# Second attention: two heads' values in one block of 32 rows, and the way back in another PSUM bank

## The chip, the cores and the metric

The kernel runs on one core of a Trainium2 chip. Its engines work from queues of their own, each in order, and meet at semaphores: TensorE (PE in the profile, its weight loads PEld), VectorE (DVE), ScalarE (ACT), GpSimd (POOL) and SyncE (SP). The metric is device time in microseconds (us) of one execution; lower is better.

## The reference

```python
def attn_b(x, wq, w_down, wk_up, wv_up, wo):      # 16 heads of 8, T = 256
    q = (x @ wq).reshape(B, T, H, D)
    lat = x @ w_down
    k = (lat @ wk_up).reshape(B, T, H, D)
    v = (lat @ wv_up).reshape(B, T, H, D)
    q, k = _apply_rope(q, cos, sin), _apply_rope(k, cos, sin)
    scores = jnp.einsum('bhqd,bkhd->bhqk', q, k) * scale
    scores = jnp.where(allowed[None, None], scores, jnp.finfo(scores.dtype).min)   # pages of 32
    attn = jax.nn.softmax(scores, axis=-1)
    out = jnp.einsum('bhqk,bkhd->bqhd', attn, v).reshape(B, T, E)
    return out @ wo

x = x + attn_a(layernorm(x)); x = x + ffn(layernorm(x))     # x: 8 x 256 x 128
x = x + attn_b(layernorm(x)); x = x + ffn(layernorm(x))     # ffn: 8 experts, top 1
```

## The kernel before, in words

The whole model is one program. Token tiles of 128 stay in `x`; four stages follow each other: first attention, expert layer, second attention, expert layer. The change is in the second attention, which runs from about 238 to 400 us of the span.

The second attention is a pipeline of rounds, written out by hand for each engine as `b_round(b, p)`, with b from -1 to 8: rounds -1 and 0 are written out, rounds 1 to 4 are a hardware loop of two rounds per pass, rounds 5 to 8 are written out again and carry the router of the second expert layer between their steps. A round works on several batches at once: queries and latents of batch b+3 (`b_q`, `b_kv`), transposed queries and keys of b+1 (`b_tq`, `b_tk`) with their scores in query order for the row maxima (`b_scores`, four steps q), scores in key order and exponentials of batch b (`b_scoresT`, `b_exp`), products with the values (`b_values`, four steps q of four heads), and the finish of batch b-1. Flags of a round say which of these exist: c is batch b, l batch b-1, n batch b+1, nnn batch b+3.

PSUM is addressed by bank. `pb[0]` holds query and key transpositions, query projection and latent (`b_transpose`, `b_q`); `pb[2]` and `pb[3]` and a part of `S4` hold the scores whose maxima VectorE takes (`b_max`); the rest of `S4` holds the scores in key order. `pb[1]` holds everything on the way out of a batch:

- `b_values` writes each of its four heads to 32 partitions: 8 rows of results, one row of denominators (a column of ones in `Vb`) and 23 rows of zeros.
- ScalarE copies each of the four blocks to `OTb` (`b_outT`, semaphore `ot`).
- `b_natural` transposes one half of the tokens (u) of the four blocks back, VectorE divides by the denominators into `att` (`b_normal`), and both are done twice.
- TensorE transposes `att` (line 1633, called the way back below), VectorE copies it to `attT` (828), TensorE multiplies by `wo` (1648), and VectorE adds to `x` (837).

The maxima leave VectorE for GpSimd (`b_maxima`, semaphore `ms`), which splits them into three bf16 parts; TensorE transposes these as the last step of a round (1656), and ScalarE's copy `mT` feeds the next round's `b_scoresT`. VectorE also turns queries and keys (`b_turn_q` reads `pb[0]`, semaphore `turnq`; `b_turn_k`) and repeats split parts (`b_repeat`). ScalarE takes transposed queries and the second half of the keys out of `pb[0]` (`b_qT`, `b_kT`, semaphore `kTa`); the third step of `b_scores` waits for that second half.

## Time and profile before

| | us |
|---|---|
| median of three runs | 496.66 |
| lowest and highest of them | 492.86, 503.06 |
| the profiled execution | 485.88 |
| its span, first to last instruction | 484.1 |
| PE busy in it | 405.5 |
| DVE busy in it | 309.4 |

The profiled execution lies below all three timed runs. The chain of waits in the profile is followed back from the last instruction to whatever released each step, so an engine's share of it says how long the end depended on that engine.

### The profile page before, as it was taken

The page shows a single profiled execution, that of the slowest core. Times are in us where ns is not written, and L with a number is a line of the kernel's source. Part 1 is how long each engine was busy: PE and PEld are TensorE (multiplying, and loading weights), DVE is VectorE, ACT ScalarE, POOL GpSimd, SP SyncE. Part 2 cuts the span into 40 slices and gives each one's busy share as a digit, 9 for nine tenths or more (in the row PEclk, how much of TensorE's full clock was granted, in tenths as well). Part 3 has the DMA queues.
Part 4 walks back from the last instruction along what each step waited for, and adds up shares of the span by engine and source line. Part 5 has one row for each costly group of instructions (what it writes and reads, how often), then busy time and mean ns, then how long its engine had stood idle before and what let it go on. Part 6 is the DMA issues. An engine that isn't in the chain of part 4 may idle for free.

```text
span 484.1 us, 15664 instructions
## 1 busy us (share of the span) xinstructions
PE 405.5 (84%) x5266; PEld 316.0 (65%) x5267; DVE 309.4 (64%) x1125; ACT 230.9 (48%) x565; POOL 214.3 (44%) x312
## 2 busy tenths in 40 slices
PE   8998799998657999976658899999878889799980
PEld 7766588876446889963436555655555557698870
DVE  4776589888745454449575668578777646555543
ACT  2586556665403555301126656766746520255540
POOL 4443345565721344524555535734821533144440
PEclk9999999999868999988688999999999876899995
DMA  8899900000001212130000000000000000121116
GB/s 240 273 209 347 317 7 15 12 11 11 19 17 37 59 56 65 43 93 2 1 1 2 1 1 3 0 0 0 2 2 1 30 29 22 35 62 55 57 46 184
DMA packets 44500, 28.67 MB, mean 59 GB/s; under 512 B 7233, under 2 KB 40641, under 8 KB 44449
## 3 DMA queue, kind: packets, MB, share of 16 engines
q1 hardware_dynamic: 38256, 20.90, 15.5%
q0 software_dynamic: 2496, 5.13, 2.9%
q10 hardware_dynamic: 3696, 1.97, 1.4%
q8 instruction: 31, 0.51, 0.4%
q14 instruction: 21, 0.16, 0.1%
HBM read 12.83 MB, written 15.16 MB: 58 GB/s over the span
## 4 chain that ended last, share of the span: by engine, by line
PE 52%; DVE 21%; issue 9%; DMA 8%; ACT 4%; DVEq 2%; POOL 2%; SPq 0%; POOLq 0%; ACTq 0%
PE S L1438 6%; PE banks L1448 6%; PE S L1346 5%; PE banks L1305 5%; DVE nm L760 4%; PE banks L1322 3%; PE banks L1482 3%; DMA slots<-yo,token 3%; PE banks L1565 2%; DMA xg<-rows 2%; PE banks L1332 2%; DVE nm L767 2%; PE S L1278 2%; PE banks L1576 2%; DVE stat L438 2%
## 5 line engine op out<-in xcount | busy, mean ns | idle before, releaser
L919 ACT ACTIVATE E<-S,nmax 128x256 f32<-128x256 f32 x128 | 59.2, 478 | 40.2 <-DVE nmax L544 40.2
L1151 POOL DMA_INDIRECT slots<-yo,token x46 | 44.1, 958 | 72.9 <-DVE yo L700 71.5
L1014 ACT ACTIVATE E<-S 128x1536 f32<-128x1536 f32 x32 | 46.4, 1451 | 22.7 <-PE S L1541 22.6
L1110 POOL TENSOR_TENSOR vs<-Va,rden 128x512 f32<-128x512 f32 x32 | 33.3, 1039 | 52.5 <-DVE rden L579 50.5
L1438 PE MATMUL S<-xgT,W1s 128*128 128x128 f32 x368 | 51.3, 282 | 1.4 <-DVE xgT L686 1.3
L1448 PE MATMUL banks<-W,hT 128*128 x368 | 48.8, 276 | 0.2
L976 ACT ACTIVATE hT<-S,b 128x128 f32<-128x128 f32 x92 | 28.8, 364 | 41.2 <-PE S L1438 41.2
L1438 PEld LDWEIGHTS S<-xgT,W1s 128*128 128x128 f32 x368 | 44.6, 191 | 4.6 <-issue 2.1
L760 DVE TENSOR_REDUCE nm<-banks 128x2 f32<-128x512 f32 x64 | 41.1, 685 | 8.7 <-PE banks L1508 8.7
L1448 PEld LDWEIGHTS banks<-W,hT 128*128 128x128 f32 x368 | 44.8, 192 | 0.5 <-issue 0.5
L544 DVE TENSOR_REDUCE nmax<-S 128x4 f32<-128x1024 f32 x32 | 39.0, 1219 | 8.0 <-PE S L1346 7.6
L1278 PE MATMUL S<-cst 128*128 128x256 f32 x120 | 39.0, 478 | 0.0
L1346 PE MATMUL S<-QT,keys 64*128 64x256 f32 x256 | 36.6, 403 | 1.3 <-issue 1.3
L964 ACT COPY W1s<-W 128x512 f32 x46 | 28.4, 618 | 16.2 <-issue 8.1
L684 DVE TENSOR_TENSOR token<-xg,pad 128x1 uint32<-128x1 f32 x46 | 7.4, 160 | 43.0 <-PE S L1438 25.1
L1535 PE MATMUL S<-mT,sel 64*128 64x256 bf16 x128 | 31.7, 280 | 0.0
L1278 PEld LDWEIGHTS S<-cst 128*128 128x128 f32 x120 | 27.8, 246 | 4.0
L691 DVE TENSOR_SCALAR hT<-S,b 128x128 f32<-128x128 f32 x92 | 27.8, 344 | 2.9 <-PE S L1438 2.8
L1088 POOL DMA_INDIRECT rows<-yg,pos x20 | 19.6, 980 | 18.7 <-DVE pos L506 13.7
L1322 PE MATMUL banks<-E,vs 128*32 128x64 f32 x1024 | 22.6, 228 | 6.2 <-POOL vs L1110 3.3
L1079 POOL TENSOR_TENSOR rstd<-rstd,consts 128x2 f32<-128x2 f32 x32 | 25.7, 804 | 2.5
L919 ACT ACTIVATION_READ_ACCUMULATOR E<-S,nmax 128x1 f32 x128 | 26.7, 209 | 0.0
(185 smaller groups left out, 940.1 us busy)
## 6 DMA issues: line engine op xcount, KB each, us to landing
rows<-zeros SPq DMA_DIRECT2D x1, 8768.0 KB, 31.8
xg<-rows SPq DMA_DIRECT2D x46, 64.5 KB
W<-in_L_ffn_W SPq DMA_DIRECT2D x1, 2048.0 KB, 10.7
x<-in_L_attn_a_x SPq DMA_DIRECT2D x4, 256.0 KB, 5.5
yg<-slots SPq DMA_DIRECT2D x8, 128.0 KB, 3.6
yg<-slots ACTq DMA_DIRECT2D x8, 128.0 KB, 3.7
slots<-yo,token POOLq DMA_INDIRECT x46
yg<-in_select SPq DMA_DIRECT2D x1, 512.0 KB, 7.4
```

Of the source, the lines that this page charges most:

```text
L544: dve.tensor_reduce(nmax[:, hp, :], S4[:, 2 * (hp % 2):2 * (hp % 2) + 2, :] .rearrange("p h (c q) -> p h c q", c=2), AX.X, ALU.max, negate ...
L760: dve.tensor_reduce(nm[:, 1, 4 * q + h:4 * q + 4:2], pb[2 + h][:, :].rearrange("p (d k) -> p d k", d=2), AX.X, ALU.max, negate=True).then_ ...
L919: last = act.activation(E[:, hp, h, c, :], S[hp % 2][:, h, c * T:(c + 1) * T], ACT.Exp, bias=nmax[:, hp, k:k + 1], accum_out=den[:, hp, k: ...
L1014: act.activation(Eb[:, q % 2, :, :], S4[:, 0:3, :], ACT.Exp, scale=SCALE_B).then_inc(bs["exp"], 1)
L1110: pool.tensor_tensor(vs[:, q, :, :, :], v, r, ALU.mult).then_inc(a_vs, 1)
L1151: pool.indirect_dma_start(out=y_dram, out_offset=bass.IndirectOffsetOnAxis(token[:, turn_at, :], 0), in_=yo[:, turn_at % 2, :], in_offset=None
L1278: pe.matmul(S4[:, k, 0:2 * P], ident, cst[:, 0:2 * P], start=True, stop=True)
L1322: last = pe.matmul(pb[2][32 * jp:32 * jp + 32, 64 * h:64 * h + 64], vs[:, q, h, c, 32 * jp:32 * jp + 32], E[:, q, h, c, 64 * jp:64 * jp + ...
L1346: last = pe.matmul(S[hp % 2][:, h, c * T:(c + 1) * T], KH[rows, p, hp, 4 * c:4 * c + 4, :], QT[rows, p, :, hp * RT:(hp + 1) * RT], start=T ...
L1438: last = pe.matmul(hidden(par, c), W1s[:, par, c * P:(c + 1) * P], xgT[:, par, :], start=True, stop=True)
L1448: last = pe.matmul(pb[2 - par][:, 0:D], hT[:, 1 - par, c, :], W2[:, bass.ds(e, 1), c, :].squeeze(1), start=(c == 0), stop=(c == MC - 1))
L1535: return pe.matmul(dst, sel[rows[h], n, :], mT[rows[h], :, :], start=False, stop=True)
```

## The change

- Heads 4k+j share a block of 32 rows in twos: the values of the first of a pair stand in columns 0 to 7 of `Vb` with ones in column 8, those of the second in columns 16 to 23 with ones in column 24. The second of two steps of `b_values` adds into what the first left in `pb[1]`. A batch has two blocks of results where it had four.
- ScalarE copies two blocks (`b_outT(b, p, 0)` after step 1, `b_outT(b, p, 1)` after step 3). `b_natural` makes four transpositions, once, and `b_normal` runs once on 32 denominators and 256 numbers per partition.
- The order of heads that this gives in `att` is met by loading the rows of `wo` in that order: sixteen transfers behind the zeroing of the slots, with a semaphore of their own, where one transfer stood among the weights.
- The way back and the product with `wo` go to `pb[0]`. The way back moves behind the last step of `b_scores`; in rounds with batch b+3 it waits for `turnq` and `latT` of that batch, whose readers use `pb[0]`. The wait for the addition to `x` moves ahead of the query transpositions.

```diff
@@ -181,3 +181,3 @@
         OTb = vs[:, :, :, :, :].rearrange("p s h c n -> p (s h c n)").rearrange(
-            "p (a q t) -> p a q t", a=2, t=T)
+            "p (a q t) -> p a q t", a=2, t=T)[:, :, 0:2, :]
         spare = OT[:, :, :, :, :].rearrange("p h j s i -> p (h j s i)").rearrange("p (k u c) -> p k u c", k=2, u=2)
@@ -234,2 +234,3 @@
         b_loaded = sem("b_loaded")
+        wo_loaded = sem("wo_loaded")
         sel_loaded = sem("sel_loaded")
@@ -301,2 +302,12 @@
 
+        def head_at(g):
+
+
+            return 8 * (g // 8) + 4 * (g % 2) + (g % 8) // 2
+
+        def heads(t, q):
+
+
+            return t.rearrange("p (k q j) r -> p k q j r", q=2, j=4)[:, :, q, :, :]
+
         def b_parts(eng, chain, p, k):
@@ -375,3 +386,2 @@
                 sp.dma_start(wkv[u * LAT:(u + 1) * LAT, D:2 * D], wvup_in).then_inc(b_loaded, 16)
-            sp.dma_start(wo[:, :], wo_in).then_inc(b_loaded, 16)
             sp.dma_start(wg[:, :], wg_in).then_inc(w_loaded, 16)
@@ -386,2 +396,5 @@
                          zeros[:, :].unsqueeze(1).to_broadcast([P, CHUNKS, D])).then_inc(slots_zero, 16)
+            for g in range(HB):
+                h = head_at(g)
+                sp.dma_start(wo[g * DB:(g + 1) * DB, :], wo_in[h * DB:(h + 1) * DB, :]).then_inc(wo_loaded, 16)
 
@@ -769,11 +782,12 @@
 
-            def b_normal(b, u):
+            def b_normal(b):
 
-                dve.wait_ge(bs["on"], b * 2 + u + 1)
-                o = pb[1][:, :].rearrange("p (h r) -> p h r", r=32)
-                dve.reciprocal(rsum[:, u, :], o[:, :, DB]).then_inc(bs["rsum"], 1)
-                dve.wait_ge(bs["rsum"], b * 2 + u + 1)
+                dve.wait_ge(bs["on"], b + 1)
+                o = pb[1][:, :].rearrange("p (g r) -> p g r", r=16)
+                r = rsum[:, :, :].rearrange("p u h -> p (u h)")
+                dve.reciprocal(r, o[:, :, DB]).then_inc(bs["rsum"], 1)
+                dve.wait_ge(bs["rsum"], b + 1)
                 waits(dve, bs["at"], b)
-                dve.tensor_tensor(att[:, u, :].rearrange("p (h d) -> p h d", d=DB), o[:, :, 0:DB],
-                                  rsum[:, u, :].unsqueeze(2).to_broadcast([P, HB, DB]), ALU.mult
+                dve.tensor_tensor(att.rearrange("p u (h d) -> p (u h) d", d=DB), o[:, :, 0:DB],
+                                  r.unsqueeze(2).to_broadcast([P, 2 * HB, DB]), ALU.mult
                                   ).then_inc(bs["att"], 1)
@@ -806,3 +820,3 @@
                     norm_stats(3, b - 3, (b - 3) % 2)
-                if l: b_normal(b - 1, 0)
+                if l: b_normal(b - 1)
                 if isinstance(b, int) and b == 7:
@@ -815,3 +829,2 @@
                     norm_stats(3, 5, 1)
-                if l: b_normal(b - 1, 1)
                 if isinstance(b, int) and b == 7:
@@ -827,3 +840,3 @@
                     dve.wait_ge(bs["at"], b)
-                    dve.tensor_copy(attT[:, :, :], pb[1][:, 0:T].rearrange("p (u t) -> p u t", u=2)
+                    dve.tensor_copy(attT[:, :, :], pb[0][:, 0:T].rearrange("p (u t) -> p u t", u=2)
                                     ).then_inc(bs["attT"], 1)
@@ -836,3 +849,3 @@
                     xs = x[:, bass.ds((b - 1) * 2, 2), :]
-                    dve.tensor_tensor(xs, xs, pb[1][:, 0:T].rearrange("p (u c) -> p u c", u=2), ALU.add
+                    dve.tensor_tensor(xs, xs, pb[0][:, 0:T].rearrange("p (u c) -> p u c", u=2), ALU.add
                                       ).then_inc(bs["x"], 1)
@@ -1015,5 +1028,5 @@
 
-            def b_outT(b, p, q):
-                act.wait_ge(bs["pv"], b * 4 + q + 1)
-                act.copy(OTb[:, p, q, :], pb[1][:, 0:T]).then_inc(bs["ot"], 1)
+            def b_outT(b, p, k):
+                act.wait_ge(bs["pv"], b * 4 + 2 * k + 2)
+                act.copy(OTb[:, p, k, :], pb[1][:, 0:T]).then_inc(bs["ot"], 1)
 
@@ -1023,3 +1036,3 @@
                 if router_at(b, 0) == 3: b_router(b, 0)
-                if l: b_outT(b - 1, 1 - p, 3)
+                if l: b_outT(b - 1, 1 - p, 1)
                 if nn: b_v(b + 2, p)
@@ -1031,3 +1044,2 @@
                 if c: b_exp(b, 1)
-                if c: b_outT(b, p, 0)
                 if n: b_kT(b + 1, 1 - p)
@@ -1036,4 +1048,3 @@
                 if nnn: b_latent(b + 3)
-                if c: b_outT(b, p, 1)
-                if c: b_outT(b, p, 2)
+                if c: b_outT(b, p, 0)
                 if c: b_exp(b, 3)
@@ -1095,3 +1106,5 @@
             pool.wait_ge(bs["const"], 2)
-            pool.memset(Vb[:, :, :, :, DB:DB + 1], 1.0).then_inc(bs["const"], 1)
+            for q in range(2):
+                pool.memset(heads(Vb[:, :, :, :, :].rearrange("p a u h r -> p (a u h) r"), q)[:, :, :, 16 * q + DB:16 * q + DB + 1],
+                            1.0).then_inc(bs["const"], 1)
 
@@ -1197,6 +1210,6 @@
                 waits(pool, bs["pv"], b * 4 - 4)
-                z = zeros[:, :].rearrange("p (h d) -> p h d", d=DB)
-                for u in range(2):
-                    last = pool.tensor_tensor(Vb[:, p, u, :, 0:DB], vst[:, p, u, :].rearrange("p (h d) -> p h d", d=DB), z,
-                                              ALU.add)
+                z = zeros[:, :].rearrange("p (k j d) -> p k j d", j=4, d=DB)
+                for q in range(2):
+                    last = pool.tensor_tensor(heads(Vb[:, p, :, :, :].rearrange("p u h r -> p (u h) r"), q)[:, :, :, 16 * q:16 * q + DB],
+                                              heads(vst[:, p, :, :].rearrange("p u (h d) -> p (u h) d", d=DB), q), z, ALU.add)
                 last.then_inc(bs["vb"], 1)
@@ -1565,13 +1578,14 @@
                     pe.matmul(pb[1][32 * h:32 * h + 32, 0:T], Vb[:, p, 0, 4 * q + h, :],
-                              Eb[:, q % 2, h % 2, (h // 2) * T:(h // 2 + 1) * T], start=True, stop=False)
+                              Eb[:, q % 2, h % 2, (h // 2) * T:(h // 2 + 1) * T], start=(q % 2 == 0), stop=False)
                 for h in range(4):
                     last = pe.matmul(pb[1][32 * h:32 * h + 32, P:T], Vb[:, p, 1, 4 * q + h, :],
-                                     Eb[:, q % 2, 2, h * P:(h + 1) * P], start=False, stop=True)
+                                     Eb[:, q % 2, 2, h * P:(h + 1) * P], start=False, stop=(q % 2 == 1))
                 last.then_inc(bs["pv"], 1)
 
-            def b_natural(b, p, u):
-                if u == 0:
-                    pe.wait_ge(bs["ot"], b * 4 + 4)
-                for q in range(4):
-                    last = pe.transpose(pb[1][:, q * P:(q + 1) * P], OTb[:, p, q, u * P:(u + 1) * P], ident)
+            def b_natural(b, p):
+                pe.wait_ge(bs["ot"], b * 2 + 2)
+                for u in range(2):
+                    for k in range(2):
+                        last = pe.transpose(pb[1][:, (2 * u + k) * P:(2 * u + k + 1) * P],
+                                            OTb[:, p, k, u * P:(u + 1) * P], ident)
                 last.then_inc(bs["on"], 1)
@@ -1587,2 +1601,3 @@
                         kT_there(b, 1)
+                    if l: waits(pe, bs["x"], b - 1)
                     b_tq(b + 1, 1 - p, 0)
@@ -1590,3 +1605,2 @@
                 if l:
-                    waits(pe, bs["x"], b - 1)
                     b_values(b - 1, 1 - p, 3)
@@ -1600,3 +1614,3 @@
                 b_router(b, 0, (5,), router_first)
-                if l: b_natural(b - 1, 1 - p, 0)
+                if l: b_natural(b - 1, 1 - p)
                 b_router(b, 1, (7,), router_first)
@@ -1612,9 +1626,5 @@
                 if c:
-                    waits(pe, bs["att"], b * 2 - 1)
+                    waits(pe, bs["att"], b)
                     b_values(b, p, 0)
                 if n: b_tk(b + 1, 1 - p, 1)
-                if l:
-                    if c: pe.wait_ge(bs["ot"], b * 4 + 1)
-                    else: pe.wait_ge(bs["att"], b * 2 - 1)
-                    b_natural(b - 1, 1 - p, 1)
                 b_router(b, 1, (7,), router_second)
@@ -1624,20 +1634,17 @@
                 if nnn: b_q(b + 3, 1 - p)
-                if c:
-                    if l: pe.wait_ge(bs["att"], b * 2)
-                    else: pe.wait_ge(bs["ot"], b * 4 + 1)
-                    b_values(b, p, 1)
+                if c: b_values(b, p, 1)
+                b_router(b, 2, (7,), router_second)
+                if n: b_scores(b + 1, 1 - p, 3)
                 if l:
-                    pe.wait_ge(bs["att"], b * 2)
-                    if c: pe.wait_ge(bs["ot"], b * 4 + 2)
+                    pe.wait_ge(bs["att"], b)
+                    if nnn:
+                        pe.wait_ge(bs["turnq"], b + 4)
+                        pe.wait_ge(bs["latT"], b + 4)
                     for u in range(2):
-                        last = pe.transpose(pb[1][:, u * P:(u + 1) * P], att[:, u, :], ident)
+                        last = pe.transpose(pb[0][:, u * P:(u + 1) * P], att[:, u, :], ident)
                     last.then_inc(bs["at"], 1)
-                b_router(b, 2, (7,), router_second)
-                if n: b_scores(b + 1, 1 - p, 3)
-                if l and c: pe.wait_ge(bs["attT"], b)
                 if c:
-                    pe.wait_ge(bs["ot"], b * 4 + 2)
+                    pe.wait_ge(bs["ot"], b * 2 + 1)
                     b_values(b, p, 2)
                     b_scoresT(b, p, 3)
-                    pe.wait_ge(bs["ot"], b * 4 + 3)
                 b_router(b, 3, (7,), router_first)
@@ -1645,5 +1652,5 @@
                 if l:
-                    if not c: pe.wait_ge(bs["attT"], b)
+                    pe.wait_ge(bs["attT"], b)
                     for u in range(2):
-                        last = pe.matmul(pb[1][:, u * D:(u + 1) * D], attT[:, u, :], wo[:, :], start=True, stop=True)
+                        last = pe.matmul(pb[0][:, u * D:(u + 1) * D], attT[:, u, :], wo[:, :], start=True, stop=True)
                     last.then_inc(bs["y"], 1)
@@ -1688,4 +1695,5 @@
 
-            pe.wait_ge(b_loaded, 112)
-            pe.wait_ge(bs["const"], 3)
+            pe.wait_ge(b_loaded, 96)
+            pe.wait_ge(wo_loaded, 16 * HB)
+            pe.wait_ge(bs["const"], 4)
             pe.wait_ge(copied, len(copies))
```

How TensorE's queue stands in the second half of the first looped round, before: `b_values` of step 1 (lines 1565, 1568), the way back (1633), the fourth step of `b_scores` (1508, 1516), and the head of `b_values` of step 2.

```order
L1565 MATMUL banks<-E,Vb 32x256 x3
L1568 MATMUL banks<-E,Vb 32x128 x4
L1633 MATMUL banks<-cst,OT 128x128 [waits b_ot,b_att]
L1633 MATMUL banks<-cst,OT 128x128
L277 ISA
L1508 MATMUL banks<-keys,QT 128x256 [waits b_max]
L277 REGISTER_ALU
L1508 MATMUL banks<-keys,QT 128x256 [waits b_max]
L1508 MATMUL banks<-keys,QT 128x256 x2
L1516 MATMUL S<-keys,QT 128x128 [waits b_max]
L1516 MATMUL S<-keys,QT 128x128 x3
L1565 MATMUL banks<-E,Vb 32x256 [waits b_exp,b_ot,b_attT]
```

The same stretch of TensorE's queue after the change (1578 and 1581 are `b_values`, 1521 and 1529 `b_scores`, 1644 the way back).

```order
L1581 MATMUL banks<-E,Vb 32x128 x4
L278 ISA
L1521 MATMUL banks<-keys,QT 128x256 [waits b_max]
L278 REGISTER_ALU
L1521 MATMUL banks<-keys,QT 128x256 [waits b_max]
L1521 MATMUL banks<-keys,QT 128x256 x2
L1529 MATMUL S<-keys,QT 128x128 [waits b_max]
L1529 MATMUL S<-keys,QT 128x128 x3
L1641 REGISTER_ALU [waits b_att]
L1644 MATMUL banks<-cst,OT 128x128 [waits b_latT,b_turnq]
L1644 MATMUL banks<-cst,OT 128x128
L1647 ISA
```

The way back now stands behind the scores and waits for the turned queries and the latent; the next step of `b_values` no longer waits for `attT`.

VectorE's queue in the same round, before, from the maxima of step 1 (760, 767) over the second `b_normal` (774, 777) to the maxima of step 2.

```order
L760 TENSOR_REDUCE nm<-banks 128x2 [waits b_s]
L766 REGISTER_ALU
L767 TENSOR_REDUCE nm<-S 128x4 [waits b_s]
L772 REGISTER_ALU
L774 RECIPROCAL rsum<-banks 128x16 [waits b_on]
L777 TENSOR_TENSOR OT<-banks,rsum 128x128 [waits b_at,b_rsum]
L759 ISA
L760 TENSOR_REDUCE nm<-banks 128x2 [waits b_s]
```

The same stretch of VectorE's queue after the change (773 and 780 are the maxima).

```order
L773 TENSOR_REDUCE nm<-banks 128x2 [waits b_s]
L779 REGISTER_ALU
L780 TENSOR_REDUCE nm<-S 128x4 [waits b_s]
L772 ISA
L773 TENSOR_REDUCE nm<-banks 128x2 [waits b_s]
```

The second `b_normal` between two steps of maxima is gone; the first one, ahead of the maxima of step 0, has twice the size.

## Rows read from the trace of the kernel before

**Rows 1.** The chain that ended last: shares of the span by engine.
```profile
PE 52%; DVE 21%; issue 9%; DMA 8%; ACT 4%; DVEq 2%; POOL 2%; SPq 0%; POOLq 0%; ACTq 0%
```

**Rows 2.** Stretches: busy time of PE, PEld, DVE, ACT, POOL; granted clock; DMA share; GB/s.
```profile
253.00:270.00 17.00, 14.04 (x189) 9.24 (x186) 10.37 (x23) 10.65 (x13) 8.76 (x16) 0.85 0.01 2
...
304.00:321.00 17.00, 15.43 (x221) 10.03 (x220) 11.72 (x29) 10.78 (x15) 8.83 (x16) 1.00 0.00 0
...
356.00:374.00 18.00, 14.90 (x217) 9.95 (x214) 13.27 (x44) 11.16 (x14) 2.77 (x8) 1.00 0.01 2
```

**Rows 3.** Timeline of PE in round 3: start, us, engine, line, [idle before].
```profile
311.07 0.39 PE L1516 MATMUL S<-keys,QT 64*128 64x128 bf16 x4
...
312.18 0.62 PE L1482 MATMUL banks<-identb,ks 128*128 128x128 bf16 x8
312.74 0.66 PE L1576 MATMUL banks<-cst,vs 128*128 128x128 f32 x4
...
314.14 0.49 PE L1508 MATMUL banks<-keys,QT 64*128 64x256 bf16 x4
...
317.13 0.41 PE L1633 MATMUL banks<-cst,OT 128*128 128x128 f32 x2 [0.58 <-ACT vs L1018]
...
321.34 0.28 PE L1656 MATMUL S<-identb,ms 128*128 128x128 bf16 x2
```

**Rows 4.** Timeline of DVE in round 3.
```profile
308.63 0.26 DVE L774 RECIPROCAL rsum<-banks 128x16 f32<-128x16 f32 x1 [0.90 <-PE banks L1576]
...
309.13 1.28 DVE L760 TENSOR_REDUCE nm<-banks 128x2 f32<-128x512 f32 x2
...
314.56 1.29 DVE L760 TENSOR_REDUCE nm<-banks 128x2 f32<-128x512 f32 x2 [0.54 <-PE banks L1508]
...
317.57 0.29 DVE L733 TENSOR_TENSOR turn<-banks,cst 128x128 f32<-128x128 f32 x1
317.76 0.42 DVE L828 COPY OT<-banks 128x256 f32<-128x256 f32 x1
318.09 1.29 DVE L760 TENSOR_REDUCE nm<-banks 128x2 f32<-128x512 f32 x2
```

**Rows 5.** Timeline of ACT in round 3: second half of the keys.
```profile
312.84 1.01 ACT L1009 COPY keys<-banks 128x1024 bf16<-128x1024 bf16 x1
```

**Rows 6.** Timeline of POOL in round 3: last step of the maxima.
```profile
320.96 0.27 POOL L1191 TENSOR_TENSOR ms<-nmr,ms 128x32 bf16<-128x32 f32 x1
```

**Rows 7.** DVE's groups by form: count, busy us, mean ns of one, idle before.
```profile
L579 DVE RECIPROCAL rden<-den 128x4 f32<-128x4 f32 x32 | 5.4, 170 | 1.3 <-ACT E L919 1.3
...
L777 DVE TENSOR_TENSOR OT<-banks,rsum 128x128 f32<-128x128 f32 x16 | 4.7, 292 | 0.6
...
L774 DVE RECIPROCAL rsum<-banks 128x16 f32<-128x16 f32 x16 | 4.1, 256 | 10.3 <-PE banks L1576 10.3
...
L837 DVE TENSOR_TENSOR x<-x,banks 128x256 f32<-128x256 f32 x4 | 1.7, 419 | 1.6 <-PE banks L1648 1.6
```

**Rows 8.** Timeline of PE in round 6: first scores, way back.
```profile
361.61 0.40 PE L1508 MATMUL banks<-keys,QT 64*128 64x256 bf16 x4 [1.27 <-issue]
...
369.31 0.41 PE L1633 MATMUL banks<-cst,OT 128*128 128x128 f32 x2 [0.78 <-ACT vs L1018]
```

**Rows 9.** Timeline of DVE in round 6: the last maxima.
```profile
370.09 1.28 DVE L760 TENSOR_REDUCE nm<-banks 128x2 f32<-128x512 f32 x2
```

**Rows 10.** Timeline of PE in rounds 7 and 8.
```profile
381.54 0.66 PE L1576 MATMUL banks<-cst,vs 128*128 128x128 f32 x4 [1.02 <-ACT vs L1018]
...
386.79 0.66 PE L1633 MATMUL banks<-cst,OT 128*128 128x128 f32 x2 [0.58 <-ACT vs L1018]
...
395.28 0.66 PE L1576 MATMUL banks<-cst,vs 128*128 128x128 f32 x4 [0.49 <-ACT vs L1018]
396.68 0.66 PE L1576 MATMUL banks<-cst,vs 128*128 128x128 f32 x4 [0.74 <-DVE OT L777]
398.02 0.69 PE L1633 MATMUL banks<-cst,OT 128*128 128x128 f32 x2 [0.68 <-DVE OT L777]
```

6 lines of the change are left out of this document (3 added, 3 removed).

## The prediction

> **What bounds the kernel now.** I read the chain of waits first: TensorE has half of it, VectorE a fifth [rows 1]. Those shares mix four stages, so I went to the stretches of the second attention. In a looped round of about 17 us TensorE is busy for 15.4 us at the full granted clock, VectorE for 11.7 and ScalarE for 10.8 [rows 2]. That looks like a stage bound by TensorE. The timelines of one round (round 3, 304.3 to 321.3) say something narrower: the round closes on a tie. TensorE starts the transposition of the maxima's parts at 321.34 without idle time [rows 3], and GpSimd's last step for these parts ended at 320.96 + 0.27 = 321.23 [rows 6], 0.11 us earlier, which is what a signal costs here. So two chains reach the end of the round together: TensorE's own queue, and maxima on VectorE, split on GpSimd, transposition. From the start of the last maxima on VectorE, 318.09 [rows 4], to the transposition, 321.34, the second chain takes 3.25 us whatever TensorE does between. An edit that relieves TensorE alone gains nothing in these rounds unless the last maxima start earlier too.
>
> **Step 0 of the looped rounds: a longer division.** The way out of a batch still starts with four transpositions at the same place, but the division behind them has 32 denominators and 256 products. A reciprocal goes from 170 ns for 4 columns to 256 ns for 16, or 7.2 ns a column, so 32 columns take 0.37 us, 0.115 more. A product of 128 columns takes 0.292, one of 256 0.419, 0.13 more [rows 7]. The first maxima start right behind the division (308.63 and 309.13, [rows 4]), and TensorE's scores of step 1 wait for them (the group at 311.07 starts 0.06 us after the maxima end, [rows 3]). So this part comes 0.245 us later. If the reciprocal cost no more, it would be 0.13; nothing makes it negative.
>
> **Middle of the round: four transpositions and a wait less.** Before, TensorE issues the second four at 312.74, about 0.6 us of queue [rows 3]. What follows could move up by as much, but the third step of the scores needs the second half of the keys. Those are transposed at 312.18, copied by ScalarE from 312.84 for 1.01 us, and ready at 313.85 [rows 5]; the scores ran at 314.14 [rows 3]. The cover is thus 0.29 us less the signal, 0.06. With the 0.245 from step 0 the keys are ready at 314.10 and the scores run at 314.16: 0.02 later than before, not 0.6 earlier. The transpositions removed are worth nothing here. ScalarE's removed copy of results stood in time in which it waited for the key transposition anyway, and goes free of charge.
>
> **End of the round: the new wait.** The way back now needs the turned queries of batch b+3 out of the same bank. VectorE turns them behind the maxima of step 2 and the repeats, 3.30 us after those maxima begin: 314.56 to 317.57 + 0.29 = 317.86 [rows 4]. So with maxima at 314.58 they are done at 317.88 and TensorE may start at 317.94. TensorE has finished the fourth step of the scores more than a microsecond earlier and waits; queued behind it are the values of step 2, the last scores in key order, the product with `wo` and the projection of keys. VectorE's next instruction is the copy `attT`, which can start when the way back is written, 0.41 us [rows 3] and a signal of 0.03 later: 318.38. Before, the way back was done at 317.54, ahead of VectorE, and the copy started at 317.76 behind the turning. Hence the last maxima start 0.62 us later, and by the 3.25 us above so does the end of the round. TensorE's own queue does not gain it back: it loses the 0.58 us wait for the second result copy [rows 3], but starts the values of step 2 about when it did and then idles 0.6 us for the maxima. Four looped rounds (1 to 4): **+2.5 us**. The ends are 0.3 a round, if the way back and signal overlap with VectorE's drain, and 0.8: +1.2 to +3.2.
>
> **Rounds 5 and 6** have no batch b+3, so no wait for turned queries. In round 5 the first maxima wait for a router copy and not for the division, and the way back lands as VectorE gets to it: 0. In round 6 the first scores wait for router positions that VectorE computes behind the division (1.27 us idle at 361.61, [rows 8]), so 0.245 comes on; and the way back, which ran at 369.31 under the maxima of step 2, now stands behind the fourth scores, whose last group needs these maxima finished. By the same reckoning the copy starts at 369.91 and the last maxima at 370.25, where 370.09 was [rows 9]: **+0.4 us** (0 to 0.6).
>
> **Rounds 7 and 8** have no next batch: the finish itself is the path. In round 7 TensorE's wait of 0.58 us for the third result copy ahead of the way back goes [rows 10]: -0.6. The wait of 1.02 at 381.54 goes too, but behind it the router waits for GpSimd's deviations, so I take nothing of it and keep 1.6 as the other end. In round 8 the two passes of transposition and division stand in line: 395.28 to 396.68 and 396.68 to 398.02, where the way back starts [rows 10]. One pass of 1.34 + 0.245 = 1.59 us replaces 2.74: **-1.1**. Together **-1.7 us** (-2.8 to -1.1).
>
> **What costs nothing, and its cover.** The sixteen loads of `wo` are issued behind the zeroing at the start, and SyncE has nothing to do until the first expert layer; first use is over 200 us later. GpSimd places the values in a finer pattern; it is busy for 8.8 of 17 us in a round [rows 2] and idle ahead of the maxima, so it would have to take microseconds longer to show. The second fill of ones comes where GpSimd waits for ScalarE. The accumulation of two heads into one block takes the same matmuls.
>
> **Sum:** 2.5 + 0 + 0.4 - 1.7 = **+1.2 us**. The profiled execution takes 485.88 us and would take 487.1. The timed runs lie higher, 492.86 to 503.06, by something that this stage does not set; I add the same 1.2 to their median of 496.66 and predict **497.9 us**. One measurement of this kernel can tell a change from none at about 2%, some 10 us; the whole forecast lies far inside.
>
> **Rival 1: TensorE is the bound, and the tie is slack.** Then each round of 1 to 6 gives 0.6 us of transpositions and the 0.58 or 0.78 wait, together 1.2 (6 x 1.2 = 7.2), and the end gives 1.7: -8.9, 487.8 us. For it speaks the busy share of 15.4 in 17 [rows 2]. Against it speaks that the last maxima, not TensorE, release the end of the round, and that the removed wait comes back as a wait for turned queries. Chance 0.2.
>
> **Rival 2: the clock falls.** TensorE would wait some 1.1 us for the turned queries and 0.6 us for the maxima in each looped round. In round 0 the granted clock averaged 0.85 over 17 us [rows 2]: 30% of it, 5.1 us, at 1.2 instead of 2.4 GHz, worth up to half of that, 2.6 us. If each looped round fell so, 4 x 2.6 = 10.4 comes on top of 1.2: 508.3 us, slower than before. It decides once a round's waits reach what preceded round 0. Against it: the stretch with round 6's waits of 1.27 and 0.78 us [rows 8] kept a granted clock of 1.00 [rows 2]. The Trainium skill (TensorE: Matmul & The Clock Gate, section "A second HAM failure mode: psum-queue depth-cycling") says that many short idle gaps between groups of matmuls can make the clock fall over and over. By that rule the time would be this rival's; the trace of round 6 does not agree with it. Chance 0.06.
>
> **Rival 3: the round does not feel the new wait.** If VectorE's copy were late for another reason, or turning ended sooner than I reckon, the looped rounds stay as they are, and only the end changes: -1.3, 495.4 us. Chance 0.14.
>
> **How the numbers follow.** The forecast has 0.6, with its own span of 495 to 499.5 from the bounds above (1.2 + 0 - 2.8 = -1.6 and 3.2 + 0.6 - 1.1 = +2.7). Medians of so few runs can move by some 3 us when single runs differ by 10. The range of 489 to 502 takes in the forecast and rival 3 with that scatter and the nearer half of rival 1, and leaves out rival 2. Faster by over 2% would be below 486.7: part of rival 1 with luck, 0.07. Slower by over 2%, above 506.6: rival 2, 0.05. Within 2%: 0.88.
>
> **What would show it.** In the changed profile: looped rounds 0.3 to 0.8 us longer from one `mT` copy to the next; TensorE idle some 1.1 us before the way back, released by VectorE's turning, and some 0.6 before the last transposition, released by GpSimd; the third step of scores right behind ScalarE's key copy; from the end of round 6 to the second expert layer 1 to 3 us less. I am wrong if looped rounds get shorter, if the wait before the way back is small, or if the granted clock in them is below 1.00.

## The result: 0.9 to 1.7% slower, inside the forecast's range, and by more than the forecast's waits

The changed kernel takes 498.0 us in the median (492.07 to 502.85), the kernel before, run again beside it, 494.51 (487.18 to 503.06). The ratio is 1.013, interval 1.009 to 1.017, so about +6.5 us where +1.2 was forecast; single executions of each kernel fall into a faster and a slower group, and the ratio compares the faster ones, so it is more than the quotient of the medians (1.007, +3.5 us). A second set of runs gave 1.020 (1.013 to 1.027). The first profiled execution took 502.85 us, the slowest of its twenty, so the rows here are from a second profile of the same kernel (498.31 us, span 496.5). Lines after the change have other numbers: way back 1644, product with `wo` 1655, transposition of the maxima's parts 1663, second half of the keys 1022, `attT` 841, `yg` 475.

The chain of waits of the changed kernel, to set beside [rows 1]: VectorE's share falls from 21 to 15%, GpSimd's rises from 2 to 8.

```profile
PE 49%; DVE 15%; issue 14%; POOL 8%; DMA 7%; DVEq 2%; ACT 2%; SPq 1%; POOLq 0%; ACTq 0%
```

TensorE's waits from round 0 to round 7 (line, what it waited for, us in total, times, longest). The wait for the turned queries is there, 0.8 us in each looped round, and GpSimd now ends each of rounds 0 to 6:

```profile
PE S L1663 <- POOLq L1205: 5.7, 7, 1.2
PE banks L1644 <- DVE turn L746: 3.2, 4, 0.8
...
PE banks L1264 <- DVE yg L475: 1.6, 1, 1.6
PE banks L1521 <- issue: 1.5, 1, 1.5
...
PE banks L1521 <- ACT keys L1022: 1.2, 4, 0.3
```

Stretches of the same profile, columns as in [rows 2]: rounds 3, 5 and 6. Round 3, a looped round, keeps the full clock; rounds 5 and 6 do not (0.91), and there lies much of the loss.

```profile
309.10:327.40 18.30, 15.67 (x219) 9.73 (x220) 11.83 (x28) 10.41 (x13) 9.05 (x16) 1.00 0.00 0
...
345.10:364.60 19.50, 15.77 (x211) 10.27 (x212) 15.13 (x40) 10.54 (x13) 10.92 (x21) 0.91 0.00 1
364.60:384.00 19.40, 16.18 (x213) 10.65 (x210) 12.79 (x40) 10.18 (x12) 2.77 (x8) 0.91 0.01 2
```

TensorE in round 3, the places of [rows 3]. The third step of the scores waits 0.29 us for the key copy, the way back waits for the turning, and the last transposition for GpSimd:

```profile
319.25 0.50 PE L1521 MATMUL banks<-keys,QT 64*128 64x256 bf16 x4 [0.29 <-ACT keys L1022]
...
323.02 0.44 PE L1644 MATMUL banks<-cst,OT 128*128 128x128 f32 x2 [0.81 <-DVE turn L746]
...
327.07 0.28 PE L1663 MATMUL S<-identb,ms 128*128 128x128 bf16 x2 [0.54 <-POOLq L1205]
```

VectorE in the same round, as [rows 4]: the copy `attT` waits 0.53 us for the way back and stands ahead of the last maxima, and from these (323.84) to the transposition above it is 3.23 us, 3.25 before. Counted from the `mT` copy that opens the round (309.12 here, 304.30 before), the maxima of step 2 start 0.30 us later than before (10.56 against 10.26) and the last maxima 0.93 (14.72 against 13.79): 0.30 us come from the first half of the round, 0.63 from the late copy.

```profile
313.55 0.36 DVE L788 RECIPROCAL rsum<-banks 128x32 f32<-128x32 f32 x1 [0.90 <-PE banks L1589]
313.94 0.42 DVE L791 TENSOR_TENSOR OT<-banks,rsum 128x256 f32<-128x256 f32 x1
...
319.68 1.29 DVE L773 TENSOR_REDUCE nm<-banks 128x2 f32<-128x512 f32 x2 [1.74 <-PE banks L1521]
...
322.69 0.28 DVE L746 TENSOR_TENSOR turn<-banks,cst 128x128 f32<-128x128 f32 x1
323.50 0.42 DVE L841 COPY OT<-banks 128x256 f32<-128x256 f32 x1 [0.53 <-PE banks L1644]
323.84 1.28 DVE L773 TENSOR_REDUCE nm<-banks 128x2 f32<-128x512 f32 x2
```

ScalarE in the same round, as [rows 5]; its end is 318.99:

```profile
317.98 1.01 ACT L1022 COPY keys<-banks 128x1024 bf16<-128x1024 bf16 x1 [0.86 <-PE banks L1495]
```

### The profile page after: what moved, and what is told of

It reads as the page before. It is cut to its first block, busy times and chain, and to the rows that moved or that the text cites. A ratio compares the mean times of both kernels' runs of the same rounds, so it can differ in the third digit from the quotient of the medians.

```text
span 501.0 us, 15560 instructions
## 1 busy us (share of the span) xinstructions
PE 423.3 (84%) x5234; PEld 326.4 (65%) x5235; DVE 308.5 (62%) x1109; ACT 225.7 (45%) x549; POOL 214.0 (43%) x313
## 4 chain that ended last, share of the span: by engine, by line
PE 48%; DVE 16%; issue 15%; POOL 9%; DMA 7%; DVEq 2%; ACT 2%; POOLq 0%; SPq 0%; ACTq 0%
PE S L1451 6%; PE banks L1461 6%; PE S L1359 6%; PE banks L1318 5%; PE banks L1335 3%; PE S L1291 3%; DMA slots<-yo,token 2%; PE banks L1495 2%; PE banks L1345 2%; DVE nm L773 2%; PE banks L1270 2%; DVE stat L451 2%; DMA xg<-rows 2%; PE banks L1264 1%; DVE nmax L557 1%
## 5 line engine op out<-in xcount | busy, mean ns | idle before, releaser
L1291 PE MATMUL S<-cst 128*128 128x256 f32 x120 | 41.6, 503 | 0.0
L1359 PE MATMUL S<-QT,keys 64*128 64x256 f32 x256 | 38.6, 420 | 1.0 <-issue 1.0
L1548 PE MATMUL S<-mT,sel 64*128 64x256 bf16 x128 | 33.7, 296 | 0.0
L1291 PEld LDWEIGHTS S<-cst 128*128 128x128 f32 x120 | 29.4, 260 | 4.5
L1549 PE MATMUL S<-QT,keys 64*128 64x256 bf16 x128 | 27.5, 297 | 0.0
L1359 PEld LDWEIGHTS S<-QT,keys 64*128 64x128 f32 x256 | 23.0, 194 | 6.5 <-issue 3.8
```

Of the source, the lines that this page charges most:

```text
L1291: pe.matmul(S4[:, k, 0:2 * P], ident, cst[:, 0:2 * P], start=True, stop=True)
L1359: last = pe.matmul(S[hp % 2][:, h, c * T:(c + 1) * T], KH[rows, p, hp, 4 * c:4 * c + 4, :], QT[rows, p, :, hp * RT:(hp + 1) * RT], start=T ...
L1548: return pe.matmul(dst, sel[rows[h], n, :], mT[rows[h], :, :], start=False, stop=True)
```

## The experiments

All times of rounds are differences of the starts of the copy `mT` on ScalarE; "end" runs from the `mT` copy of round 6 to the router's totals behind round 8. A star marks a granted clock of 0.90 or 0.91 in the round, all others have 1.00.

| us | r1 | r2 | r3 | r4 | r5 | r6 | end (clock) |
|---|---|---|---|---|---|---|---|
| before | 17.09 | 16.79 | 17.36 | 16.79 | 17.49 | 17.71 | 38.05 (0.78) |
| before again (e9) | 17.09 | 16.78 | 17.45 | 16.81 | 17.46 | 17.70 | 38.04 (0.78) |
| changed, first profile | 18.95* | 17.69 | 18.17 | 17.70 | 19.48* | 19.47* | 41.24 (0.64) |
| changed again (e1) | 17.91 | 17.74 | 18.27 | 17.69 | 19.47* | 19.44* | 39.73 (0.63) |
| e2 way back in old bank | 17.29 | 17.11 | 17.55 | 17.12 | 17.41 | 18.76* | 37.13 (0.77) |
| e3 copy late | 17.31 | 17.15 | 17.24 | 17.15 | 16.87 | 19.02* | 39.12 (0.71) |
| e4 keys first | 17.84* | 16.55 | 17.00 | 16.55 | 16.97 | 18.61* | 34.39 (0.85) |
| e5 GpSimd waits | 17.91 | 17.70 | 18.19 | 17.70 | 17.64 | 18.29 | 35.98 (0.78) |
| e6 busy in round 6 | 17.92 | 17.71 | 18.19 | 17.71 | 19.46* | 18.29 | 37.42 (0.74) |
| e7 e4 + positions first | 17.98* | 16.64 | 17.00 | 16.56 | 16.98 | 16.84 | 40.33 (0.68) |
| e8 e3 + keys, positions first | 17.76* | 16.59 | 16.66 | 16.63 | 16.47 | 16.83 | 38.19 (0.75) |
| e10 bank alone | 18.80* | 17.58 | 17.97 | 17.48 | 19.76* | 18.24 | 36.84 (0.82) |
| e11 e8 + busy in round 0 | 16.73 | 16.59 | 16.66 | 16.59 | 16.46 | 16.82 | 38.68 (0.72) |
| e12 changed, e5 + e6 + busy | 17.90 | 17.71 | 18.19 | 17.70 | 17.65 | 18.29 | 39.83 (0.67) |

**e1, the changed kernel again.** 

> The changed kernel once more, to have its rounds beside the others of this set and from a profile with a better granted clock than the first one (0.881). My theory: looped rounds 2 to 4, from one mT copy to the next, stay 0.8 to 0.9 us longer than before (17.09, 16.79, 17.36 us), the new wait before the way back being about 0.8 us; the time stays 1.0 to 1.5% above the kernel before. Rival, the clock: the longer rounds of the first profile (round 1 +1.9, rounds 5 and 6 +2.0 and +1.8 us, all at a granted clock of 0.91) are what the change costs, and they show the low clock again at the same places. If instead rounds 1, 5 and 6 come back to within 1 us of before at a clock of 1.00, the low clock there was chance.

Ratio 1.020 (1.013 to 1.027), median 497.07. Rounds 2 to 4 are 0.90 to 0.95 longer (0.81 to 0.91 in the first profile), and round 1, at the full clock now, +0.82, so the low clock of the first profile's round 1 is not what the change costs (more on it at e11). Rounds 5 and 6 repeat their +2.0 and +1.7 and their low clock.

**e2, the way back in its old bank.** The main lines; the copy `attT` reads the old bank too, the values of step 2 wait for `attT` as before the change, and the wait for the turned queries moves to the product with `wo`.

```diff
...
                 if c: b_values(b, p, 1)
+                if l:
+                    pe.wait_ge(bs["att"], b)
+                    if c: pe.wait_ge(bs["ot"], b * 2 + 1)
+                    for u in range(2):
+                        last = pe.transpose(pb[1][:, u * P:(u + 1) * P], att[:, u, :], ident)
...
-                        pe.wait_ge(bs["turnq"], b + 4)
-                        pe.wait_ge(bs["latT"], b + 4)
-                    for u in range(2):
-                        last = pe.transpose(pb[0][:, u * P:(u + 1) * P], att[:, u, :], ident)
```

> The changed kernel with the way back (two transpositions of att) in the result bank again, at its old place behind the values of step 1, and only the product with wo in the bank of the query transpositions. Nothing then waits for the turned queries before the way back. My theory (the wait for turned queries delays the copy attT and with it the last maxima): looped rounds within 0.3 us of before, that is 0.6 to 0.9 us shorter than the changed kernel's, and the time 3 to 5 us below the changed kernel, at or a little under the kernel before (-1.5 to +1 us). Rival, the sharing itself (longer division, two heads into one block) costs the rounds: looped rounds stay 0.8 to 0.9 us above before and the time stays 1.3% above it. Rival, TensorE is the bound: rounds 0.5 us or more shorter than before, time 4 us or more below it.

489.93 us, ratio 1.005 (1.000 to 1.010). The looped rounds are 0.57 to 0.72 us shorter than e1's and 0.19 to 0.33 longer than before: some seven tenths of the loss are the bank and its wait, the rest the sharing. Round 5 is back at 17.41. The time is 2.4 us above the kernel before by the ratio, where at most +1 was expected; round 6, at the low clock, is 1.05 us longer than before.

**e3, the copy behind the last maxima.**

```diff
                 if nnn: b_turn_q(b + 3)
-                if l:
+                if l and not n:
                     dve.wait_ge(bs["at"], b)
...
                 if n: b_max(b + 1, 3)
+                if l and n:
+                    dve.wait_ge(bs["at"], b)
+                    dve.tensor_copy(attT[:, :, :], pb[0][:, 0:T].rearrange("p (u t) -> p u t", u=2)
...
```

> The changed kernel with one instruction of VectorE moved in the rounds that have a next batch: the copy attT stands behind the last maxima and not ahead of them; everything else, the wait for turned queries before the way back too, stays. My theory: the loss is VectorE's order, maxima held up by a copy that is late; so the last maxima start as soon as the turned queries are done, the looped rounds lose 0.4 to 0.8 us against the changed kernel, and the time falls by 2 to 4 us, though TensorE still waits about 0.8 us before the way back. Rival, TensorE's idle time before the way back is itself the loss (its queue is the bound): rounds stay within 0.15 us of the changed kernel's and the time within 1 us.

490.25 us, ratio 1.000 (0.994 to 1.005). One instruction moved on VectorE takes 0.54 to 1.03 us off each looped round, while TensorE's wait of 0.81 for the turned queries stays. TensorE's idle time was not the loss; the late copy ahead of the maxima was. Round 5, 2.6 us shorter than e1's, shows another loss that went with it (see e5). VectorE in e3's round 3:

```profile
318.18 0.28 DVE L746 TENSOR_TENSOR turn<-banks,cst 128x128 f32<-128x128 f32 x1
318.38 1.28 DVE L773 TENSOR_REDUCE nm<-banks 128x2 f32<-128x512 f32 x2
...
320.17 0.41 DVE L849 COPY OT<-banks 128x256 f32<-128x256 f32 x1
```

**e4, keys first.** e2, and on TensorE `b_tk(b + 1, 1 - p, 1)` ahead of `b_values(b, p, 0)`.

```diff
+                if n: b_tk(b + 1, 1 - p, 1)
                 if c:
                     waits(pe, bs["att"], b)
                     b_values(b, p, 0)
-                if n: b_tk(b + 1, 1 - p, 1)
```

> As e2, and on TensorE the transposition of the second half of the keys goes ahead of the values of step 0. ScalarE's copy of these keys, on which the third step of the scores waits in the changed kernel (0.29 us), can then start right behind the exponential of step 1. My theory (the third step of the scores, and with it both chains of the round, hangs on the key copy): scores of step 2 start 0.3 to 0.5 us earlier than in e2, and looped rounds are 0.2 to 0.5 us shorter, the time 1 to 3 us below e2 and below the kernel before. Rival, maxima on VectorE have another cause for their start (the maxima of step 1, or exponentials): rounds as in e2 within 0.15 us.

486.57 us, ratio 0.997 (0.993 to 1.001). The third step of the scores starts 9.48 us behind the `mT` copy where e2 has 10.03, and rounds 2 to 4 are 0.55 to 0.57 shorter than e2's, a little more than expected: the key copy does set the middle of the round. TensorE in e4's round 3 (`mT` at 305.60):

```profile
315.08 0.49 PE L1521 MATMUL banks<-keys,QT 64*128 64x256 bf16 x4
```

**e5, GpSimd waits for `yg` in round 5.**

```diff
+                if isinstance(b, int) and b == 5:
+                    pool.wait_ge(norm[3]["xn"], 1)
                 if there(b + 1):
                     b_place_v(b + 1, 1 - p)
```

> The changed kernel with one wait added on GpSimd: in round 5 it places the values of the next batch only when VectorE has written the first normalized chunk yg of the router. In the changed kernel VectorE's two instructions for yg take 1.86 us there, 0.59 before, while GpSimd places the values and forms the remainders beside them; TensorE waits 1.65 us for yg and then works at the lower clock for about 3 us. Theory (the two engines hinder each other, because in the changed kernel GpSimd has come 0.6 us forward against VectorE in this round): yg takes 0.6 us, TensorE's wait is 0.3 to 0.5 us, the clock stays at its upper level and round 5 is 17.3 to 18.3 us instead of 19.47. Rival (yg is slow, or the round long, for another reason): yg stays at 1.8 us, or TensorE's low clock stays, and the round at 19 us or more. Round 6 stays at 19.4 in both. Time: 1 to 2 us under the changed kernel.

493.12 us, ratio 1.013 (1.007 to 1.020), so the expected 1 to 2 us less does not show in the time, whose interval is too wide for it. `yg` takes 0.59, TensorE waits 0.38 for it, and the round 17.64 at the full clock: theory. That round 6 came back to 18.29 as well was not expected. In e1's round 5, VectorE's two instructions, each shown in its own narrow window of the timeline:

```profile
348.17 0.64 DVE L475 TENSOR_SCALAR yg<-x,mv,rstd 128x128 f32<-128x128 f32 x1
...
348.73 1.30 DVE L475 TENSOR_SCALAR yg<-x,mv,rstd 128x128 f32<-128x128 f32 x1
```

and GpSimd beside them in e1:

```profile
347.86 0.87 POOL L1213 TENSOR_TENSOR Vb<-vst,zeros 128x128 f32<-128x128 f32 x2
348.68 1.26 POOL L325 TENSOR_TENSOR rest<-turn 128x512 f32<-128x512 f32 x1
```

VectorE's first ends 0.08 behind GpSimd's placing, its second 0.09 behind GpSimd's remainders (349.94). Before, they took 0.34 us each; the second started at some 341.7, just ahead of GpSimd's placing at 341.81. In e3, where the round ahead ends earlier, `yg` starts 0.45 us ahead of the placing (342.36, 342.81) and takes 0.60. In e5 the two engines do not overlap:

```profile
350.10 0.59 DVE L475 TENSOR_SCALAR yg<-x,mv,rstd 128x128 f32<-128x128 f32 x2
```

**e6, TensorE busy in round 6's wait.** Three idle matmuls, `if isinstance(b, int) and b == 6: keep_busy(3, 3)`, ahead of the wait for the positions.

```diff
+                if isinstance(b, int) and b == 6:
+                    keep_busy(3, 3)
                 if n and router_at(b, 0) is not None:
                     pe.wait_ge(norm[3]["xnT"], router_at(b, 0))
```

> The changed kernel with three idle matmuls of 128x256 (f32, result not used) on TensorE in round 6, between the router's ranks and its wait of 1.50 us for the router's positions. Nothing that any engine waits for becomes earlier. In five profiles of the changed kernel and its variants TensorE works at the lower clock for some 3.4 us after or within 1.1 us of this wait's end; before the change the wait is 1.27 us and the clock stays up. Theory (the longer wait, by the longer division, lets the clock fall, and that is 1 us of round 6): with TensorE busy in the wait the granted clock of round 6 is 1.00, and the round is 0.8 to 1.3 us shorter, 18.1 to 18.6 instead of 19.44. Rival (the round is longer by its waits alone, and the clock costs nothing since other engines are waited for): the round stays within 0.3 us of 19.44.

493.49 us, ratio 1.012 (1.004 to 1.020). Round 6 is 18.29 at a clock of 1.00, as expected; with the same instructions and waits, but for the idle matmuls, e1 has 19.44 at 0.91. The clock is 1.15 us of that round. The time does not show it: the ratio is 1.012 beside the changed kernel's 1.013 and 1.020, with intervals that overlap. (The low clock, expected within 1.1 us of the wait's end, begins with it in e1 and 1.7 us behind it in e3.)

**e7, positions ahead of the division in round 6.** e4 with one order changed on VectorE:

```diff
+                b_router(b, 0, (6,), router_second)
                 if l: b_normal(b - 1)
...
-                b_router(b, 0, (5, 6), router_second)
+                b_router(b, 0, (5,), router_second)
```

> As e4, and in round 6 VectorE computes the router's positions ahead of the division and not behind it. Theory: the wait of 1.50 us on TensorE falls to 0.7 to 0.9, the clock does not fall in round 6, and the round is 1.3 to 2 us shorter than e4's 18.61, so 16.6 to 17.3 us; the others as in e4 (16.55 to 17.0). Time 1 to 3 us below e4, 4 to 6 us below the kernel before. Rival: the division, now 0.7 us later, holds up the maxima or the values of step 0, and the round gains less than 0.5 us.

485.24 us, ratio 0.995 (0.991 to 1.000). The time, by its ratio 2 to 3 us below the kernel before, is not the expected 4 to 6. TensorE's wait falls to 0.78 and round 6 to 16.84, 1.77 below e4's, as the theory had it:

```profile
359.73 0.39 PE L1522 MATMUL banks<-keys,QT 64*128 64x256 bf16 x4 [0.78 <-issue]
```

**e8, e3 with keys first and positions first.** The diffs of e3, e4 (only the order on TensorE) and e7 together.

> All of e3 (the way back in the bank of the query transpositions, copy attT behind the last maxima), the key transposition ahead of the values of step 0 as in e4, and round 6 as in e7. If the maxima on VectorE and the split on GpSimd bound the looped round, it is 16.3 to 16.9 us, as short as e4's or 0.1 to 0.3 us shorter, since no copy stands ahead of the last maxima; if TensorE's wait for the turned queries bounds it, the rounds stay at e3's 17.1 to 17.3 us. Time: 484 to 487 us in the first case, 488 to 490 in the second.

485.83 us, ratio 0.994 (0.988 to 1.000). Rounds 2 to 6 take 16.47 to 16.83, the first case, though the way back waits for the turned queries in rounds 2 to 4.

**e9, the kernel before again.**

> The kernel before, unchanged, against itself: a second profile of its rounds and of its end, and a ratio that shows how far a comparison of equals strays. All theories: ratio 1.00 within 0.01. If the explanation of the changed kernel's rounds holds, looped rounds are again 17.1, 16.8, 17.4, 16.8 us, yg in round 5 takes about 0.6 us, and the wait of 1.27 us in round 6 again leaves the clock at its upper level (round 17.7). Rival for round 6: if its clock falls here too and the round takes 18.8, the fall is not the change's. For the end of rounds 7 and 8, from the last mT copy to the router's totals: 38.05 us before, 35.98 to 41.24 in four profiles of the changed kernel's same instructions; a second value more than 2 us from 38.05 says that the end cannot be compared between single profiles.

492.23 us where its comparison's median was 493.85. Every round and the end agree within 0.09 us with the first profile; the wait in round 6 is 1.26 and the clock stays up. So for this kernel rounds of single profiles can be compared, and the fall in round 6 is not the old kernel's. The changed kernel's end does not repeat so: 35.98 to 41.24 us in five profiles (its own two, e5, e6 and e12).

**e10, the bank alone, on the kernel before.** The main lines; the way back stands behind the last step of the scores as in the changed kernel, and the product with `wo`, the copy and the addition to `x` use the same bank.

```diff
...
-                        last = pe.transpose(pb[1][:, u * P:(u + 1) * P], att[:, u, :], ident)
...
+                    if nnn:
+                        pe.wait_ge(bs["turnq"], b + 4)
+                        pe.wait_ge(bs["latT"], b + 4)
                     for u in range(2):
...
+                        last = pe.transpose(pb[0][:, u * P:(u + 1) * P], att[:, u, :], ident)
...
```

> The kernel before with one part of the change alone: way back and product with wo in the bank of the query transpositions, with the wait for the turned queries. Values of one head per 32 rows, four blocks of results and two divisions of half the size, as before. My theory (the wait for the turned queries delays attT and the last maxima): looped rounds 0.5 to 0.7 us longer than before, 17.6, 17.4, 18.0 and 17.4 us, the division's 0.245 and the later key copy not being there. Rival (the bank costs nothing without the longer division): rounds within 0.15 us of before. Time 1.5 to 3 us above before, more if yg in round 5 is slow here too.

496.23 us, ratio 1.012 (1.002 to 1.022). Rounds 2 to 4 are 0.61 to 0.79 longer than before; with e2's 0.19 to 0.33 for the sharing this is about the changed kernel's 0.82 to 0.95 (2.9 us over these three rounds, 2.8 in e1). `yg` takes 1.85 us here too, so the slow round 5 comes with the bank and not with the sharing. Round 6 waits 1.25, keeps its clock and takes 18.24, 0.53 longer than before.

**e11, e8 with TensorE busy at the end of round 0.**

```diff
+                if isinstance(b, int) and b == 0:
+                    pe.wait_ge(bs["max"], 12 * b + 24)
+                    keep_busy(2, 3)
                 if n:
                     pe.wait_ge(bs["ms"], b + 2)
```

> As e8, and at the end of round 0 two idle matmuls of 128x256 (f32, result not used) on TensorE in its wait of 1.19 us for GpSimd's parts of the maxima. In e8 the clock falls within 1 us of that wait's end, and round 1 takes 17.76 us at a granted clock of 0.90, where rounds 2 to 4 take 16.6. Theory (that wait lets the clock fall): round 1 at 1.00 and 16.6 to 16.9 us; the time 1 us below e8. Rival (the low clock comes from the stage ahead, which is at 0.6): round 1 stays at 17.7.

484.4 us, ratio 0.990 (0.985 to 0.995): a little faster than both kernels. Round 1 takes 16.73 at 1.00, a microsecond below e8's. The rival is half right: the stage ahead has a part in it. Where round 0 ran at a granted clock of 0.85 or 0.86 (before twice, e1, e2, e3, e5, e6 and e12) round 1 kept 1.00, in seven of these eight with the wait unfilled. Where round 0 ran at 0.77 to 0.79 (the first profile, e4, e7, e8, e10 and e11) round 1 fell in the five with the wait unfilled, and not in e11. One profile stands for the filled wait there.

**e12, the changed kernel without its disturbances.** The edits of e5 and e6, and e11's for rounds 0 and 6.

> The changed kernel with e5's wait on GpSimd (round 5), e6's three idle matmuls in round 6, and two more idle matmuls in TensorE's wait for the parts of the maxima at the end of rounds 0 and 6, which is 1.17 us in the changed kernel and 0.58 before. Nothing becomes earlier by any of it but yg in round 5. What is left of the change should be its waits alone: looped rounds 3.5 us over before, round 5 at 17.6, round 6 at 18.3, and the end of rounds 7 and 8, from the last mT copy to the totals, 35.9 to 37.5 us instead of 38.05. Theory: the sum is +2 to +3 us against before, a ratio of 1.002 to 1.008, and 3 to 5 us below the changed kernel. Rival (the end loses its clock whatever precedes it): the end takes 39 us or more, the ratio stays at 1.010 or above.

490.68 us, ratio 1.007 (1.002 to 1.012). Rounds 5 and 6 hold (17.65 and 18.29), and the ratio lies in the theory's range; but the end takes 39.83 us at a clock of 0.67, as its rival said. From the `mT` copy that opens round 0 to the totals this profile is 6.0 us above before, e5's 2.1, though their rounds 0 to 6 agree within 0.02 us. Stretches of the end in e5 and then in e12 (a row of each kernel's own windows):

```profile
382.94:418.92 35.98, 31.72 (x253) 22.54 (x253) 20.82 (x144) 9.57 (x15) 17.41 (x22) 0.78 0.08 27
```

```profile
376.89:416.72 39.83, 35.91 (x252) 26.26 (x253) 20.94 (x144) 9.67 (x15) 17.41 (x22) 0.67 0.08 24
```

## Why the prediction came close, and which steps were off

**The number: partly luck.** The time was forecast as 497.9 us and measured as 498.0, but the forecast added 1.2 us to a median of three runs, 496.66, and twenty runs of the kernel before have 494.51. The difference was forecast too small. What follows sets its terms beside the rows.

**The tie and the new wait: right.** The time from the last maxima to the transposition stayed 3.23 us, `attT` waits for the way back, the way back for VectorE's turning (0.81 us, forecast 1.1) and the transposition for GpSimd (0.54, forecast 0.6). e2, e3 and e10 each confirm one link. The late copy costs 0.63 us in e1's round 3, forecast 0.60. The removed transpositions were worth nothing, as forecast (e2's looped rounds are longer than before, not shorter): rival 1 is out.

**The cover in the middle of the round: mis-sized.** The step "The cover is thus 0.29 us less the signal, 0.06" took the time between the key copy's end and the scores for slack. Nearly all of it was the signal. Behind this copy TensorE still starts 0.26 us after ScalarE's end when it waits for nothing else (318.99 to 319.25), and 0.25 to 0.26 in every round of these profiles in which the third step waits for it. So the cover was 0.03 and not 0.23, and the first half of the round came 0.30 us later instead of 0.02: the division, 0.23 longer from the start of the reciprocal to the maxima, came through whole, and it started 0.10 later. Four looped rounds cost 3.5 us (e5, e12: 71.50 against 68.03) and not 2.5, a little over the upper end of 3.2 given for them.

**Round 5, taken as 0: wrong.** It is 2.0 us longer. "The way back lands as VectorE gets to it" holds, but the step looked at that copy alone. Since the end of round 4 came later, and VectorE's turning of keys, its statistics and GpSimd's deviations did not wait for it, GpSimd reached its placing 0.6 us earlier against the round (2.78 us behind the `mT` copy, 3.36 in the trace before) and ran beside VectorE's `yg`, which is bound to the round by the key transposition. e5 takes that overlap away and leaves +0.15. The Trainium skill (SBUF — State Buffer, section "Who interferes with whom") says that an instruction like `tensor_scalar` between SBUF tensors can take the ports that GpSimd uses, and that the one that issues second is blocked until the first has ended. The rows of e1 agree: 1.30 us instead of 0.34, ending 0.09 us after GpSimd's instruction. That rule was not weighed for round 5, which is what the step lacked. The runs do not part what the longer wait costs (1.65 us, 0.38 in e5) from what the clock costs behind it, which fell in all four profiles with this wait.

**Round 6, +0.4: right in size by luck, then the clock.** At the full clock it is 18.29 (e5, e6, e12), +0.58, inside the 0 to 0.6, but not made up as forecast. The division's 0.245 us is gone by step 2, whose maxima start 11.65 us behind the `mT` copy in e5 and 11.62 before. The rest, taken as 0.16, is 0.56: from these maxima to the last ones it is 3.09 us (3.08 in e1, whose clock is back up by then), 2.53 before, and e10, with the bank alone, has 3.08. The forecast's 369.91 for the copy leaves 0.47 us from the end of the maxima of step 2 (368.76 + 0.68) to it, which the way back and signals take alone; in e1 it is 0.86 (379.24 to 380.10). What is missing is the last group of scores, which starts only behind these maxima and stands ahead of the way back, 0.33 us in TensorE's queue. VectorE before and in e1, and TensorE in e1:

```profile
367.56 1.29 DVE L760 TENSOR_REDUCE nm<-banks 128x2 f32<-128x512 f32 x2 [0.54 <-PE banks L1508]
368.76 0.68 DVE L767 TENSOR_REDUCE nm<-S 128x4 f32<-128x512 f32 x1
369.75 0.42 DVE L828 COPY OT<-banks 128x256 f32<-128x256 f32 x1 [0.31 <-PE banks L1633]
```

```profile
377.36 1.29 DVE L773 TENSOR_REDUCE nm<-banks 128x2 f32<-128x512 f32 x2 [1.30 <-PE banks L1521]
378.56 0.68 DVE L780 TENSOR_REDUCE nm<-S 128x4 f32<-128x512 f32 x1
380.10 0.42 DVE L841 COPY OT<-banks 128x256 f32<-128x256 f32 x1 [0.86 <-PE banks L1644]
380.44 1.28 DVE L773 TENSOR_REDUCE nm<-banks 128x2 f32<-128x512 f32 x2
```

```profile
379.30 0.39 PE L1529 MATMUL S<-keys,QT 64*128 64x128 bf16 x4 [0.21 <-DVE nm L780]
379.63 0.44 PE L1644 MATMUL banks<-cst,OT 128*128 128x128 f32 x2
```

In the changed kernel round 6 is another 1.15 longer by a clock that falls, a part of rival 2, at a place that the rival did not name. Of six profiles with an unfilled wait of 1.5 us there (both of the changed kernel, e2, e3, e4, e5) five show the fall; three with 1.25 to 1.27 (before twice, e10), two with idle matmuls in it (e6, e12) and three with the positions first (e7, e8, e11) show none. So the fall goes with this wait; that the wait does not decide alone e5 shows, and what else does is open.

**Rounds 7 and 8, -1.7: round 8 right, round 7 not shown.** The natural transposition to the way back in round 8 takes 1.63 us (409.06 to 410.69 in e1, 404.25 to 405.88 in e5), 2.74 before [rows 10], so -1.1, and 1.63 or 1.64 in all five profiles of the changed kernel, e5, e6 and e12. At the mean clock of before, 0.78, e5's end is 2.07 shorter. But round 7 gives 0.33 of it and not 0.6 (round 8's transposition starts 21.31 us behind the `mT` copy, 21.64 before), and its way back comes later, not earlier (13.76 against 13.14). Another 0.6 lies between the way back and the product with `wo` in round 8 (1.06 us, 1.65 before), where the forecast had nothing; before, this piece began with the low clock. And in the changed kernel's two profiles, e6 and e12 the end has a mean clock of 0.63 to 0.74 and is 0.6 us shorter to 3.2 longer than before. The wait of 1.02 that went comes back as one of 1.26 for the router's positions in e5 and e12, and the clock falls there. What else sets the clock of the end is open: e12 filled the wait at the end of round 6, and the clock fell in round 7 all the same, for longer than in e5. TensorE in e1's round 8, as [rows 10]:

```profile
409.06 0.66 PE L1589 MATMUL banks<-cst,vs 128*128 128x128 f32 x4 [0.49 <-ACT vs L1031]
410.69 0.44 PE L1644 MATMUL banks<-cst,OT 128*128 128x128 f32 x2 [0.98 <-DVE OT L791]
```

**The sum.** By its waits alone the change costs 3.47 + 0.15 + 0.58 - 2.07 = +2.1 us (e5), near the forecast's +1.2, if one takes e5's end, the shortest of five, for the change's. To this come 1.8 us in round 5 (19.47 less 17.64) and 1.15 in round 6, and in most profiles 1.4 to 5.3 at the end (against e5's 35.98): +6.5 and more. From round 0 to the totals e1 is 9.0 us above before and the first profile 11.9, so single profiles do not give the +6.5 of the runs. What stands ahead of round 0 differs too, from 251.9 to 258.4 us in all profiles, 253.1 and 255.2 in those of the kernel before; why was not looked for. The loads of `wo` are not in that as far as e1 shows: they are issued by 63 us and first used at 289, as the forecast's cover had it. **Rival 2** was right that a falling clock adds to the loss, and wrong in the place and the size: rounds 2 to 4, with their waits of 0.81 and 0.54, kept the clock at 1.00 in every profile, and round 1 fell only behind the wait at the end of round 0 (e11). The Trainium skill's rule of short gaps (TensorE: Matmul & The Clock Gate, section "A second HAM failure mode: psum-queue depth-cycling") finds no support in the loop. The falls of rounds 1, 5 and 6 came beside or behind single waits of 1.15 to 1.65 us, from 0.2 us ahead of the wait's end to 1.8 behind it.
